# Routing of a two-layer gated block: selection rounds dealt out anew, and the next batch's inverse root asked for ahead of the 7th scatter

## The diff under test

Two things move and nothing is added or removed. GpSimd takes the root of the next batch behind 6 of a batch's 16 scatters and ahead of the 7th (`t % BT == 0`, `j == 6`), where it stood behind 10 and ahead of the 11th (`t % BT == 1`, `j == 2`). VectorE's rounds of the next batch are split anew: in the pass of batch 0 they were and are 2 ahead of the statistics, 1 ahead of the normalization and 2 ahead of `choose`, and the one between `choose` and `place` moves behind `place`; in the later passes they stand as 3, 2, 3, 1 and 1 where they stood as 2, 1, 2, 1 and 4.

```diff
-POW_AT = 2
+POW_AT = 6
+
+FIRST_ROUNDS = (2, 3, 5, 5)
+LATER_ROUNDS = (3, 5, 8, 9)
...
                 for j in range(TOP0):
-                    if t % BT == BT - 1 and j == POW_AT and t // BT + 1 < B:
+                    if t % BT == 0 and j == POW_AT and t // BT + 1 < B:
                         norm_scale(t // BT + 1)
                     pool.indirect_dma_start(...)
...
                 mask(b)
                 ahead = b + 1 < B
+                to_stats, to_norm, to_choose, to_place = FIRST_ROUNDS if b == 0 else LATER_ROUNDS
                 if ahead:
                     dve.wait_ge(S["sim_copied"], b + 2)
-                    top_rounds(b + 1, 0, 2)
+                    top_rounds(b + 1, 0, to_stats)
                 mix_stats(b)
                 if ahead:
-                    top_rounds(b + 1, 2, 3)
+                    top_rounds(b + 1, to_stats, to_norm)
                 mix_norm(b)
                 if ahead:
-                    top_rounds(b + 1, 3, 5)
+                    top_rounds(b + 1, to_norm, to_choose)
                 choose(b)
                 if ahead:
-                    top_rounds(b + 1, 5, 6)
+                    top_rounds(b + 1, to_choose, to_place)
                 place(b)
                 if ahead:
-                    top_rounds(b + 1, 6, ROUNDS)
+                    top_rounds(b + 1, to_place, ROUNDS)
```

## The program it belongs to

```python
sim = jnp.einsum('bhnd,bhmd->bnm', Q, K) / (jnp.sqrt(jnp.float32(d)) * H)
k = max(1, int(n * TOP_K_RATIO))                  # n = 256, k = 76
topk_vals = jax.lax.top_k(sim, k)[0]
threshold = topk_vals[:, :, -1:]
sparse_mask = (sim >= threshold).astype(sim.dtype)
A_learned = jax.nn.sigmoid(sim) * sparse_mask
A_learned = (A_learned + jnp.swapaxes(A_learned, -1, -2)) * 0.5
...
x = x + jnp.tanh(g_xattn[0]) * _L0_xattn_ref(ctx_512, _layernorm(x, axis=-1), ...)
# _L0_ffn_ref on _layernorm(x): x is 1024 x 256
logits = jnp.einsum('th,eh->te', x, gate_w)
probs = jax.nn.softmax(logits, axis=-1)
topk_w, topk_idx = jax.lax.top_k(probs, TOP_K)    # TOP_K = 8 of 64
```

## The kernel as it stood

| what | before |
|---|---|
| median of 3 runs | 631.83 us (628.87 to 633.89) |
| the profiled execution | 629.13 us |
| its span | 627.3 us |
| its granted TensorE clock, mean | 0.816 |
| GpSimd busy | 148.2 us (24%) |
| VectorE busy | 346.8 us (55%) |
| TensorE matmul busy | 450.8 us (72%) |
| scatters (L415) | 64, 65.0 us busy, 1016 ns each, 36.9 us idle before them |

### One profiled run, no edit

How to read it: one execution, slowest core, us unless ns; L and a number is a source line. 1 busy time by engine, 2 the same in 40 slices (tenths; PEclk the granted TensorE clock), 3 DMA queues, 4 the chain that set the end, 5 groups by cost and what they waited for, 6 DMA issues and landing times.

```text
span 627.3 us, 9520 instructions
## 1 busy us (share of the span) xinstructions
PE 450.8 (72%) x2922; PEld 379.7 (61%) x2922; DVE 346.8 (55%) x1027; ACT 189.5 (30%) x378; POOL 148.2 (24%) x154
## 2 busy tenths in 40 slices
PE   5155642306999999982178467997579997999696
PEld 2043422205988889962167346885468876987595
DVE  3977965494444444433657304776256776570654
ACT  3212310101333334428112124333243264416230
POOL 1307667671000000007880710005500000000000
PEclk9975565556999999995565858999789999899889
DMA  7995222285999999963330310002200000000000
GB/s 281 426 413 210 94 92 84 75 293 148 287 317 325 307 314 367 395 233 88 88 85 8 101 33 1 1 2 55 80 17 0 0 0 17 1 1 2 17 0 18
DMA packets 36438, 82.78 MB, mean 132 GB/s; under 512 B 5872, under 2 KB 15920, under 8 KB 34608
## 3 DMA queue, kind: packets, MB, share of 16 engines
q1 hardware_dynamic: 22544, 55.64, 25.3%
q0 software_dynamic: 6144, 16.79, 8.3%
q10 hardware_dynamic: 7712, 9.90, 4.4%
HBM read 50.38 MB, written 31.92 MB: 131 GB/s over the span
## 4 chain that ended last, share of the span: by engine, by line
PE 51%; DVE 15%; issue 14%; POOL 6%; SPq 4%; ACT 4%; DMA 3%; another core or an unknown queue 2%; DVEq 0%; POOLq 0%; ACTq 0%
PE PS L538 7%; POOL slots_in L415 5%; PE PS L627 5%; PE PS L548 5%; PE PS L640 3%; PE PS L642 3%; PE PS L641 3%; PE PS L684 3%; PE PS L713 2%; PE PS L601 2%; PE PS L525 2%; PE PS L705 2%; SPq L341 2%; PE PS L739 2%
## 5 line engine op out<-in xcount | busy, mean ns | idle before, releaser
L425 POOL DMA_INDIRECT GB<-slots_out,IDXG x64 | 70.3, 1098 | 218.2 <-SPq L365 139.4
L538 PE MATMUL PS<-XTE,WR 128*128 128x128 f32 (+2 forms) x512 | 79.1, 298 | 0.0
L415 POOL DMA_INDIRECT slots_in<-XNA,IDX x64 | 65.0, 1016 | 36.9 <-issue 27.6
L538 PEld LDWEIGHTS PS<-XTE,WR 128*128 128x128 f32 x512 | 70.0, 193 | 0.2 <-ACT XTE L827 0.2
L1200 DVE TENSOR_TENSOR HE<-SGE,PS 128x128 f32<-128x128 f32 (+2 forms) x64 | 20.0, 312 | 66.6 <-ACT SGE L836 64.4
L640 PE MATMUL PS<-XH,WGH 128*128 128x256 f32 x160 | 52.9, 331 | 1.0 <-DVE XL L1395 1.0
L548 PE MATMUL PS<-WR,HE 128*80 128x256 f32 (+2 forms) x198 | 53.4, 380 | 0.3 <-DVE HE L1200 0.3
L827 ACT COPY XTE<-PS 128x256 f32<-128x256 f32 (+2 forms) x64 | 26.3, 411 | 73.3 <-PE PS L525 73.3
L642 PE MATMUL PS<-XH,WGL 128*128 128x256 f32 x160 | 48.3, 302 | 0.0
L641 PE MATMUL PS<-XL,WGH 128*128 128x256 f32 x160 | 48.2, 302 | 0.0
L627 PE MATMUL PS<-WD,XW 128*128 128x256 f32 x160 | 43.3, 395 | 6.6 <-DVE TH L1280 6.5
(11 more groups left out here) (233 smaller groups left out, 941.4 us busy)
## 6 DMA issues: line engine op xcount, KB each, us to landing
WR<-in_wexp SPq DMA_DIRECT2D x64, 384.0 KB
slots_in<-GB SPq DMA_DIRECT2D x12, 1024.0 KB, 18.6
XE<-slots_in SPq DMA_DIRECT2D x24, 160.0 KB, 4.4
slots_out<-OE ACTq DMA_DIRECT2D x24, 160.0 KB, 4.1
XE<-slots_in SPq DMA_DIRECT2D x29, 128.0 KB, 4.3
slots_out<-OE ACTq DMA_DIRECT2D x29, 128.0 KB, 4.6
WGU<-in_wgu SPq DMA_DIRECT2D x1, 2560.0 KB
XE<-slots_in SPq DMA_DIRECT2D x11, 192.0 KB, 3.8
```

Of the source, the lines that this page charges most:

```text
L415: pool.indirect_dma_start(out=xs, out_offset=bass.IndirectOffsetOnAxis(ap=IDX[:, t, j:j + 1], axis=0), in_=XNA[:, t, :], in_offset=None, b ...
L425: pool.indirect_dma_start(out=GB[:, t % BT, j, :], out_offset=None, in_=ys, in_offset=bass.IndirectOffsetOnAxis(ap=IDXG[:, t, j:j + 1], ax ...
L538: last = mm(psGE[place % 2][:, a, 0:cap(place)], W13[:, k, a, :], XTE[:, place % 2, k, 0:cap(place)], start=(k == 0), stop=(k == KC - 1))
```

## Expected

Up to the experts, GpSimd's scatters were taken to bound the kernel. Resuming sooner (-0.7), four more scatters (+5.1) and three waits removed (-8.4) gave -4.0 us; 628 us was expected, range 625 to 632 us.

## Measured

Slower: a run takes 2.4% more time than it did.

The changed kernel takes 646.36 us (median of 10 runs, 643.5 to 647.86) where the kernel before takes 631.62 us (10 runs, 627.77 to 633.89). The ratio is 1.0238, with a 95% interval of 1.0212 to 1.0264: slower by about 15 us. The profiled execution after took 645.62 us, with a span of 643.8 us and a mean granted TensorE clock of 0.813, beside 629.13, 627.3 and 0.816 before.

The account below looks back on a forecast made before the run.

Parts of the forecast that it names:

- the three waits for VectorE's slots: GpSimd's idle time before the first scatter of each later batch, 1.76, 3.79 and 3.72 us; all should go, saving 8.4 us.
- GpSimd idles about 5 us in the first batch: GpSimd waits for batch 1's variance after six scatters, goes on 0.7 us sooner, with 4 more scatters to do, 5.1 us.
- the last batch starts at about 116.7 us: Start of GpSimd's last batch of scatters, forecast at 116.7 instead of 120.72 us, a gain of 4.0 us.
- everything behind the scatters shifts with them: Expert order and weights, behind the last batch, hang on the scatter chain and should shift by the same 4.0 us.
- The strongest way to a slower kernel: VectorE's slots come late in later batches, the three waits stay, 5.1 us are paid: 636 us; slower by over 1%, 0.07.

## Afterwards

### Why the prediction was wrong

I forecast 628 us, within 1% of the kernel before; the changed kernel took 646.36 us, 2.4% more. The main cause is that the change takes away GpSimd's pauses between the batches, so that its last 26 scatters run on without one, and signals of the other engines then arrive late, above all TensorE's count of the experts' tokens: its matmuls end at 119.83 us and VectorE takes it up at 134.77 us, where it did so at 119.82 us before. The experts' order and weights hang on that count. The first expert's transposes start 15.2 us later (162.61 instead of 147.40 us), as their loads wait for the order, and its product on VectorE, which stands behind the experts' weights, comes 17.5 us later (169.27 instead of 151.80 us); the span is 16.5 us longer. With GpSimd made to wait ahead of the last batch, the count was taken up at 126.30 us and the span fell to 634.6 us from 643.8; with 4 us of memsets there instead of a wait, at 126.52 us and 636.8 us.

Step by step:

- That the root behind 6 instead of 10 scatters takes away the three waits for VectorE's slots (8.4 us): right. The batches follow each other at 0.30 us.
- That GpSimd idles about 5 us in the first batch, as the variance is not ready, and goes on about 0.7 us sooner than before: right in kind, 5.20 us measured; it went on at 60.35 instead of 61.53 us, 1.2 us sooner.
- That this is the only wait which the change adds, so that the last batch starts at about 116.7 us: wrong. The next two batches wait 4.23 and 4.35 us for their variance, since ScalarE's copy of the sum started 6.3 and 5.8 us after the matmuls ended. The last batch starts at 124.98 us; the forecast of 116.7 and the two waits, 8.6 us, make 125.3.
- That everything behind the scatters shifts with them, the order of the experts included: wrong, and this is the step that decides. GpSimd's last scatter ends 2.2 us later (145.15 instead of 142.96 us), but VectorE's weights end 22.2 us later. 14.9 us of that are the late count, 6.5 us VectorE's longer waits on its own signals and 0.9 us a longer wait for TensorE's order. The forecast had no term for signals that come later when the scatters run on. SyncE too lost 7.5 us, from the order to the first weight load (12.8 us instead of 5.3).
- The strongest way to a slower kernel was to be that VectorE, with three rounds ahead of the choice of experts, gives its slots late. It did not happen: with the rounds dealt out anew and the root left in its place the kernel took 627.83 us against 627.06. With the root moved alone it took 645.74 us.

Could it have been seen? The trace of the kernel before has the sign. VectorE's step behind the ranks of the last batch was 3.33 us idle with the releaser "remote", although TensorE's ranks had ended by 116.36 us (116.12 + 0.24, in TensorE's timeline below); it started at 118.66 us, 1.7 us after GpSimd's last scatter ahead of the pause had ended (117.00 us). In batch 0 of the changed kernel, with no scatter running yet, this signal took 0.1 us. The count ended at 117.31 us in the same pause and was there when VectorE was free, at 119.82 us.

```profile
116.12 0.24 PE L494 MATMUL PS<-MB,CB 128*128 128x64 bf16 x1
```

That the pause let this signal through isn't shown: in the changed kernel the same step came 1.8 us after the ranks with the scatters running on. The trace gave a reason to ask, not the size of the loss. I summed up the pauses as idle time to be won and did not ask what else happened in them.

A rival reading was that the late order costs its time through the experts' first weight loads (SyncE issues the first at 150.63 instead of 127.09 us). With the first eight loads taken ahead of the order (weights of experts 0 to 7, whatever the order says), TensorE began the first expert 9.3 us sooner and then waited for VectorE until 169.81 us; the span stayed at 643.3 us. So the loads alone are not the cause, but they are not free of it either: with the root moved alone VectorE's weights were done at 167.88 us and the first product still waited until 169.83 us for ScalarE, behind the late loads.

Shown by the runs: the root's move alone makes the loss. A pause in the scatters ahead of the last batch or inside it gives 7 to 10 of the 16.8 us back by which the first expert's second matmul is late, also when GpSimd fills the pause with memsets. The late count delays the experts on two paths, VectorE's weights and SyncE's loads, which in the changed kernel and with the root alone end within 2 us of each other. Not shown: how the scatters hold the signals back, how many in a row it takes, and why the count got through after 12 scatters and not sooner or later.

### What to carry to other kernels

A pause of an engine that sends indirect DMAs can be doing work for the others, as here. Before it is closed, look in the trace at which signals arrive in it, by the gap between the end of the producer's record and the start of the waiting one. A wait put down to no known releaser, behind a producer whose record has long ended, is worth a question of its own: in the kernel before the last of them was 3.33 us, in the changed kernel one of 12.65 us followed it. And on an engine that runs in order, a signal that arrives late delays all that stands behind its wait, even work for another stage: here the weights of the experts stood ahead of their first product. Where two paths hang on the same late signal, freeing one of them can win nothing.

### What the runs showed of the hardware

- While GpSimd issued a scatter of 128 rows every 1.28 us, TensorE's signals came up to 14.9 us after the modelled end of the matmuls. In pauses of the scatters they came 1.6 to 1.7 us (the count of the experts' tokens) and 2.2 to 2.7 us (the sum) after the last scatter. Not every signal was late: with 8 scatters begun behind a pause, the copy of the sum started 0.03 us after the matmuls in the kernel before.
- In the changed kernel, VectorE's signals to itself (1.31 and 4.07 us of waiting) and SyncE's register reads were slowed too: reads of 0.71 us during the scatters and up to 3.6 us after the last, then 0.26 us. In the kernel before, SyncE's reads of the same order ran beside scatters as well, and the whole stretch took 5.3 us instead of 12.8.
- Memsets of GpSimd (four, 4.02 us together) did not hold the count back. The Trainium skill, SBUF — State Buffer, "Who interferes with whom", has contention between engines only in the SBUF ports that VectorE and GpSimd share, as a lock, and PE and ACT waiting on nobody. The delays here are of signals, not of operands: VectorE's steps on the experts' weights (EQ) take 0.69 us before and after, nearly all of them, while the waits between its steps grow. No run here shows whether such a port has a part in it.
